# Windowed attention: 64x32 score tiles over plain keys, and 32x64 mixing tiles over moved values

### Which function is being tuned?

```python
def attn_layer(x, Wqkv, qs, ksc, Wo):
    q, k, v = split(shift_tokens(x) @ Wqkv)          # 16 heads of 64
    q, k = rotate(l2norm(q) * qs), rotate(l2norm(k) * ksc)
    # for each window of 32 queries: keys and values of its own window and the one before
    sim = jnp.einsum('bhwie,bhwje->bhwij', bq, bk2) * QK_SCALE     # i: 32 queries, j: 64 keys
    sim = jnp.where(mask, -jnp.finfo(sim.dtype).max, sim)
    attn = jax.nn.softmax(sim, -1)
    out = jnp.einsum('bhwij,bhwje->bhwie', attn, bv2)
    return merge_heads(out) @ Wo

for i in range(6):
    x = attn_layer(...) + x
    x = ffn_layer(shift_tokens(x), ...) + x      # layer norm, up, gelu gate, down
```

### Which lines change?

Scores: the keys lie plainly in `k_t` (a pair's two heads one above the other), and each head of a window is scored by its own matmul on 64 rows and 32 columns of the array. The first head of each pair goes to one bank of PSUM and the second to the other. The mask is added in the same tiles. VectorE's copy of the upper keys is gone; ScalarE copies all 128 partitions. Scores of a unit are no longer cut in two halves; their two signals come at the end.

Mixing: `band` and its transfers are gone. Each window mixes straight from `probs_t`, on 32 rows and 64 columns: once with its own values and once with the values of the window before, which lie in `v_before`, a copy of the values moved down by 32 partitions (one or two transfers a unit). Windows 0 and 1 are mixed first (`mix_early`), then windows 2 and 3 (`mix`). `probs_t` has two buffers.

```diff
-        k_bd = sb("k_bd", [P, SEQS, PAIRS, SIDES, WINDOW + TOKENS])
-        band = sb("band", [P, 2, TILE_WINDOWS + 1, HEADS * WINDOW])
+        k_t = sb("k_t", [P, SEQS, PAIRS, WINDOW + TOKENS])
...
         v_sb = sb("v_sb", [P, SEQS, TILES, INNER])
+        v_before = sb("v_before", [P, TILES, INNER])
         att_t = sb("att_t", [P, PAIRS, P])
...
-        probs_t = sb("probs_t", [P, 2, HEADS * WINDOW])
+        probs_t = sb("probs_t", [P, 2, 2, HEADS * WINDOW])
...
-            def spread_band(u):
+            def move_values(u):
                 layer, tile, seq = place_of(u)
-                at = u % 2
-                sp.wait_ge(probs_turned, u + 1)
+                slot = SEQS - 1 - seq
+                sp.wait_ge(v_ready, u + 1)
                 if u >= 2:
-                    sp.wait_ge(mixed, u - 1)
-                else:
-                    sp.wait_ge(zero_ready, ZEROED)
-                for w in range(TILE_WINDOWS):
-                    src = slice(w * WINDOW, (w + 1) * WINDOW)
-                    sp.dma_start(band[src, at, w, :], probs_t[src, 1, :]).then_inc(band_ready[at], 16)
-                    if u in SPLIT_BANDS:
-                        continue
-                    if w > 0:
-                        sp.dma_start(band[(w - 1) * WINDOW:w * WINDOW, at, w, :], probs_t[src, 0, :])\
-                          .then_inc(band_ready[at], 16)
-                    elif tile > 0:
-                        sp.dma_start(band[P - WINDOW:P, at, TILE_WINDOWS, :], probs_t[src, 0, :])\
-                          .then_inc(band_ready[at], 16)
+                    sp.wait_ge(mixed, 2 * (u - 1))
+                sp.dma_start(v_before[WINDOW:P, tile, :], v_sb[0:P - WINDOW, slot, tile, :]).then_inc(v_moved[tile], 16)
+                if tile > 0:
+                    sp.dma_start(v_before[0:WINDOW, tile, :], v_sb[P - WINDOW:P, slot, tile - 1, :])\
+                        .then_inc(v_moved[tile], 16)
             for u in range(UNITS):
-                spread_band(u)
+                move_values(u)
...
-            def scores(u, half):
+            def scores(u):
                 layer, tile, seq = place_of(u)
-                pe.wait_ge(qk_ready[0][half], u + 1)
-                pe.wait_ge(qk_ready[1][half], u + 1)
-                pe.wait_ge(upper_keys_ready[half], u + 1)
-                if u == 0 and half == 0:
+                for half in range(HALVES):
+                    pe.wait_ge(qk_ready[0][half], u + 1)
+                    pe.wait_ge(qk_ready[1][half], u + 1)
+                if u == 0:
                     pe.wait_ge(a_exped, 2 * A_ITEMS)
-                if half == 0:
-                    if u >= 2:
-                        pe.wait_ge(att_ready, u - 1)
-                    else:
-                        if u > 0:
-                            pe.wait_ge(lowered[0], u)
-                            pe.wait_ge(lowered[1], u)
-                if u == 0 and half == 0:
                     pe.wait_ge(mask_ready, MASK_STEPS)
-                mm(wide_ps[:, half * CHUNK:(half + 1) * CHUNK], spread_b[0:2 * WINDOW, :],
-                   mask_b[0:2 * WINDOW, 0 if tile == 0 else 1, :, :].rearrange("p h j -> p (h j)"),
-                   start=True, stop=False, skip_group_check=True)
-                for pair in range(half * CHUNK_PAIRS, (half + 1) * CHUNK_PAIRS):
+                if u >= 2:
+                    pe.wait_ge(att_ready, u - 1)
+                elif u > 0:
+                    pe.wait_ge(lowered[0], u)
+                    pe.wait_ge(lowered[1], u)
+                for w in range(TILE_WINDOWS):
+                    for side in range(SIDES):
+                        feats = slice(side * HEAD_DIM, (side + 1) * HEAD_DIM)
+                        mm(wide_ps[w * WINDOW:(w + 1) * WINDOW, side * CHUNK:(side + 1) * CHUNK],
+                           spread_b[feats, w * WINDOW:(w + 1) * WINDOW],
+                           mask_b[feats, 0 if tile == 0 else 1, :, :].rearrange("p h j -> p (h j)"),
+                           start=True, stop=False, skip_group_check=True)
+                for pair in range(PAIRS):
                     for w in range(TILE_WINDOWS):
                         at = tile * P + w * WINDOW
-                        last = mm(wide_ps[w * WINDOW:(w + 1) * WINDOW, pair * P:(pair + 1) * P],
-                                  q_t[:, u % 2, pair, w * WINDOW:(w + 1) * WINDOW],
-                                  k_bd[:, seq, pair, :, at:at + 2 * WINDOW],
-                                  start=False, stop=True, skip_group_check=True)
-                last.then_inc(scored[half], 1)
-            def mix(u):
+                        for side in range(SIDES):
+                            feats = slice(side * HEAD_DIM, (side + 1) * HEAD_DIM)
+                            to = side * CHUNK + pair * 2 * WINDOW
+                            last = mm(wide_ps[w * WINDOW:(w + 1) * WINDOW, to:to + 2 * WINDOW],
+                                      q_t[feats, u % 2, pair, w * WINDOW:(w + 1) * WINDOW],
+                                      k_t[feats, seq, pair, at:at + 2 * WINDOW],
+                                      start=False, stop=True, skip_group_check=True)
+                            if pair == PAIRS - 1 and w == TILE_WINDOWS - 1:
+                                last.then_inc(scored[side], 1)
+            def mix_windows(u, windows, done):
                 layer, tile, seq = place_of(u)
+                slot = SEQS - 1 - seq
+                for pair in range(PAIRS):
+                    for own in (True, False):
+                        for side in range(SIDES):
+                            for w in windows:
+                                if not own and tile == 0 and w == 0:
+                                    continue
+                                head = SIDES * pair + side
+                                keys = slice(w * WINDOW, (w + 1) * WINDOW)
+                                feats = slice(head * HEAD_DIM, (head + 1) * HEAD_DIM)
+                                values = v_sb[keys, slot, tile, feats] if own else v_before[keys, tile, feats]
+                                probs_of = (side * PAIRS + pair) * WINDOW
+                                to = w % 2 * CHUNK + (pair * 2 + w // 2) * WINDOW
+                                last = mm(wide_ps[side * HEAD_DIM:(side + 1) * HEAD_DIM, to:to + WINDOW], values,
+                                          probs_t[keys, u % 2, 1 if own else 0, probs_of:probs_of + WINDOW],
+                                          start=pair == 0 and own and w < 2, stop=False, skip_group_check=True)
+                                if pair == PAIRS - 1 and not own and side == SIDES - 1:
+                                    last.then_inc(done, 1)
+            def mix_early(u):
                 if u == 0:
                     pe.wait_ge(stream_ready, SEQS)
                     keep_busy(a_mix_at, 10)
-                pe.wait_ge(band_ready[u % 2], bands_ready(u))
                 pe.wait_ge(v_ready, u + 1)
+                pe.wait_ge(v_moved[u % 2], moves(u))
+                pe.wait_ge(probs_turned, u + 1)
                 if u < UNITS - 1:
                     pe.wait_ge(lowered[0], u + 2)
...
                     pe.wait_ge(lowered[0], min(u + 2, UNITS))
                     pe.wait_ge(lowered[1], min(u + 2, UNITS))
                     pe.wait_ge(att_ready, u)
-                for pair in range(PAIRS):
-                    for s in range(SIDES):
-                        head = SIDES * pair + s
-                        rows = slice(s * HEAD_DIM, (s + 1) * HEAD_DIM)
-                        feats = slice(head * HEAD_DIM, (head + 1) * HEAD_DIM)
-                        probs_of = slice(head * WINDOW, (head + 1) * WINDOW)
-                        last = mm(wide_ps[rows, pair * P:(pair + 1) * P], v_sb[:, SEQS - 1 - seq, tile, feats],
-                                  band[:, u % 2, 0:TILE_WINDOWS, probs_of], start=True, stop=tile == 0,
-                                  skip_group_check=True)
-                        if tile > 0:
-                            last = mm(wide_ps[rows, pair * P:pair * P + WINDOW], v_sb[:, SEQS - 1 - seq, tile - 1, feats],
-                                      band[:, u % 2, TILE_WINDOWS, probs_of], start=False, stop=True,
-                                      skip_group_check=True)
-                last.then_inc(mixed, 1)
+                mix_windows(u, (0, 1), mixed_early)
+            def mix(u):
+                pe.wait_ge(mixed_early, early_mixes(u))
+                mix_windows(u, (2, 3), mixed)
...
-                scores(step - 1, 0)
-                scores(step - 1, 1)
+                scores(step - 1)
                 ff_turn_back(step - 3)
                 ff_up(step - 3)
+                mix_early(step - 2)
+                turn_unit(step, 1, 1)
                 mix(step - 2)
-                turn_unit(step, 1, 1)
                 ff_down_of(step - 3)
                 project_v(step)
...
```

(116 more changed lines are left out.)

### What does the profiler show before the change?

One profiled execution on the slowest core, in us unless ns is written; L12 is line 12 of the kernel. 1 busy time (PEld: TensorE's weight loads), 2 busy tenths in 40 slices (PEclk: granted clock), 3 DMA queues, 4 the chain that ended last, 5 costly groups with the idle time before them and its releaser, 6 DMA issues.

```text
span 532.7 us, 13191 instructions; the slowest of 8 cores (529.3 to 532.7 us)
## 1 busy us (share of the span) xinstructions
PE 481.9 (90%) x4865; PEld 339.4 (64%) x4865; DVE 432.7 (81%) x678; ACT 334.1 (63%) x574; POOL 343.6 (64%) x408
## 2 busy tenths in 40 slices
PE   7899987889999999999999999999999999989885
PEld 4555544457666666676666666766767667658674
DVE  4888698877997889889978888898788888986623
ACT  3356535366866776677667767776777577665543
POOL 9101367975776877777877668776788677757201
PEclk9999998999999999999999999999999999998999
DMA  8600220110143041141410611312404110110120
GB/s 207 198 2 1 50 80 2 32 45 11 26 105 100 11 113 37 41 131 35 113 45 3 165 39 36 87 36 48 149 11 123 36 25 17 36 41 2 36 50 10
DMA packets 25006, 31.08 MB, mean 58 GB/s; under 512 B 4720, under 2 KB 15728, under 8 KB 24944
## 3 DMA queue, kind: packets, MB, share of 16 engines
q1 hardware_dynamic: 24176, 29.53, 21.3%
q10 hardware_dynamic: 768, 0.72, 0.6%
HBM read 18.18 MB, written 0.26 MB: 35 GB/s over the span
## 4 chain that ended last, share of the span: by engine, by line
POOL 33%; issue 29%; DVE 12%; PE 5%; ACT 4%; SPq 1%; POOLq 0%; DVEq 0%; DMA 0%; ACTq 0%
POOL area L1448 15%; POOL area L1462 7%; DVE area L1825 5%; DVE area L1806 3%; POOL area L1456 2%; PE quad L648 2%; ACT ff_xn L1207 2%; POOL ff_rstd L1349 2%; DVE sumsq L1791 1%; POOL ff_var L1470 1%; POOL newton_b L1419 1%; POOL rnorm L1423 1%; POOL newton_a L1417 1%; POOL bounded L1404 1%; ACT guess L1126 1%
## 5 line engine op out<-in xcount | busy, mean ns | idle before, releaser
L1448 POOL TENSOR_TENSOR area<-area 128x1024 f32<-128x1024 f32 x48 | 113.6, 2366 | 42.5 <-DVE area L1825 40.8
L648 PE MATMUL quad<-w_qkv_sb,shifted 128*128 128x512 f32 x192 | 92.2, 604 | 2.7 <-DVE area L1825 1.5
L1456 POOL TENSOR_TENSOR area<-area,rnorm 128x1024 f32<-128x1024 f32 x48 | 91.5, 1908 | 3.3
L696 PEld LDWEIGHTS rest<-ident_f,area 128*128 128x128 f32 x384 | 43.9, 141 | 40.0 <-issue 27.0
L696 PE MATMUL rest<-ident_f,area 128*128 128x128 f32 x384 | 60.4, 280 | 7.0 <-ACT area L1140 2.3
L1462 POOL TENSOR_TENSOR area<-area,row_inv 128x1024 f32<-128x1024 f32 x24 | 45.7, 1902 | 30.2 <-DVE row_inv L1870 30.2
L1110 ACT ACTIVATE area<-quad 128x1024 f32<-128x1024 f32 x48 | 49.2, 1024 | 19.1 <-PE quad L648 18.6
L1791 DVE TENSOR_REDUCE sumsq<-area 128x16 f32<-128x1024 f32 x48 | 58.1, 1215 | 3.2 <-ACT area L1110 0.6
L1806 DVE TENSOR_TENSOR area<-quad,table 128x1024 f32<-128x1024 f32 x48 | 58.5, 1220 | 0.8 <-ACT area L1110 0.2
L758 PE MATMUL rest<-band,v_sb 128*64 128x128 f32 x768 | 57.6, 283 | 1.5 <-DMA band<-probs_t 1.5
L1825 DVE TENSOR_TENSOR area<-quad,table 128x1024 f32<-128x1024 f32 x48 | 58.3, 1215 | 0.1
(11 more groups left out here) (143 smaller groups left out, 902.1 us busy)
## 6 DMA issues: line engine op xcount, KB each, us to landing
band<-probs_t SPq DMA_DIRECT2D x170, 64.0 KB, 2.0
w_qkv_sb<-in_w_qkv SPq DMA_DIRECT2D x18, 512.0 KB, 7.9
w_o_sb<-in_w_o SPq DMA_DIRECT2D x6, 512.0 KB, 6.4
w_sb<-in_w SPq DMA_DIRECT2D x6, 341.0 KB, 6.7
w_sb<-in_w SPq DMA_DIRECT2D x6, 192.0 KB, 6.3
scales_sb<-in_scales SPq DMA_DIRECT2D x6, 128.0 KB, 5.3
band<-probs_t ACTq DMA_DIRECT2D x10, 64.0 KB, 2.2
area<-in_qk_pad SPq DMA_DIRECT2D x2, 256.0 KB, 4.6
```

The costliest lines, as they stand in the source:

```text
L648: last = mm(unit_ps[side][:, i * CHUNK:(i + 1) * CHUNK], shifted[:, seq, tile * P:(tile + 1) * P], w_qkv_sb[:, layer % 2, at:at + CHUNK], ...
L696: last = mm(turn_ps[:, i * P:(i + 1) * P], rotated[:, u % 2, side, at:at + P], ident_f[:, :], start=True, stop=True, is_transpose=True)
L1448: tt(rotated[:, u % 2, side, :], rotated[:, u % 2, side, :], by_sin[:, side, :], ALU.add)\
L1456: tt(unit, unit, rnorm[:, side, :].unsqueeze(2).broadcast_to([P, HEADS, HEAD_DIM]), ALU.mult)\
```

### How long did it take before?

| | before |
|---|---|
| median of 3 runs | 534.77 us (532.68 to 536.85) |
| span of the profiled execution, slowest core (core 2) | 532.7 us |
| spans of all cores | 529.3 to 532.7 us |
| busy: TensorE matmul / weight load | 481.9 / 339.4 us |
| busy: VectorE / ScalarE / GpSimd | 432.7 / 334.1 / 343.6 us |
| granted TensorE clock, mean of core 2 | 0.991 |

### What happened to the run time?

Change in run time: +36.3%.

| | before | after |
|---|---|---|
| median of 4 executions | 534.15 us (532.68 to 536.85) | 729.86 us (726.28 to 738.47) |
| ratio | | 1.3625, 95% interval 1.3555 to 1.3695 |
| profiled execution, slowest core | 532.7 us | 727.8 us |
| granted TensorE clock of that core | 0.991 | 0.815 |
| TensorE matmul busy | 481.9 us (90%) | 614.9 us (84%) |

The change costs 195.7 us. The page of the kernel after, against the earlier trace rows: the busy line, the granted clock by slices of the span (tenths of full speed), and the two mixing groups. Columns of a group: busy and mean ns of one, then idle before it. The last line is the clock's row of the page before.

A forecast was written before the change was run, and what follows sets the result against it. TensorE, busy for 90% of the span, was taken as the bound. 24 units times 1.4 us is 34, less 3 for the end, less some 6 of slack: 534.8 + 25 = 560 us, range 512 to 622.

The forecast's parts named there:

- What a weight load and matmul cost in the mixing: Mixing on TensorE: 15 ns a pair likeliest, between 10 and 23; mixing then takes 3.6 us a unit (+1.25).
- What it costs in the scores: Score matmuls on TensorE: 15 ns a pair, so 1.9 us a unit plus about 0.25 for masks (-0.55).
- The wait ahead of the scores: All scores stand behind ScalarE's 595 ns copy of the last query half, which the first half covered: +0.5 us a unit.
- The wait behind the scores: VectorE's first row maximum comes only after the last score: about +0.2 us a unit beyond what faster scores return.
- The end and the slack: Whole kernel: the end gains some 3 us, and slack absorbs some 6 us of the added time.
- What the change takes off other queues: VectorE loses key copies but isn't the bound; the band's transfers go, but mixing waited only 1.5 us for them.

### Why was the prediction wrong?

It forecast 560 us, with 622 at the most; the kernel took 729.9 against 534.2 before. The main cause is the granted TensorE clock, for which the forecast had no term: it took the clock for full throughout. It stood at 0.99 over the span before and at 0.82 after, on the slowest core: 270 of 728 us ran at 1.2 GHz instead of 2.4. Two units in the middle of that core's span kept the clock and took 21.3 us. The mean of 16 units was 26.2 us, and 17.9 before. The 4.9 us from 21.3 to 26.2, times 24 units, are 118 of the 196 us. This is an estimate and rather a low one, as both units mix a second tile, the longer work (such units took 18.3 us before). The other 3.0 to 3.4 us a unit are the longer mixing and the waits, where the forecast had 1.4.

**What a weight load and matmul cost in the mixing: right at full clock.** The forecast took 15 ns for the small tiles, between an estimate of 10 and the 23 that narrow matmuls take in the kernel before. Measured at full clock: 14.6 ns (eight in 0.117 us), whether 32 or 64 columns are streamed. The Trainium skill, "TensorEngine Tiling (Array Packing)", Instruction Overhead, advises "Don't take tiling factor from a dimension that's already small"; that doubling the columns was free here agrees with it. At half clock the same pair costs 26.6 ns. So the mixing took 6.35 us a unit where 3.6 were forecast and 2.45 were spent before. Even at full clock it took 4.5 and 4.7 us in the two units that kept it, though their 256 pairs are 3.7 us at 14.6 ns: pauses of 0.2 and 0.5 us stood in it, and the distances around its two halves are longer.

**What it costs in the scores: too high.** 15 ns were forecast. The 128 score matmuls take 1.46 us from first start to last end; less one matmul's own 0.22 that is 9.8 ns each. The gain was real, and the waits took it back. (For a pair of the wide score matmuls before, the forecast read 34 ns, with the last one's own length in it. By their starts it is 26 ns; the sum doesn't use it.)

**The wait ahead of the scores: sized too low.** +0.5 us was forecast for standing behind ScalarE's copy of the last half of the queries; 1.36 us of idle time came. ScalarE first finishes its projection's copy. In its timeline of the kernel after:

```profile
382.46 1.02 ACT L1114 ACTIVATE area<-quad 128x1024 f32<-128x1024 f32 x1
383.38 0.59 ACT L1145 ACTIVATE area<-rest 128x512 f32<-128x512 f32 x1
```

The scores start at 384.18, just behind it. ScalarE had the same two copies in this order before, and the first half of the scores (313.61 to 314.94) covered them:

```profile
313.32 1.03 ACT L1110 ACTIVATE area<-quad 128x1024 f32<-128x1024 f32 x1
314.24 0.59 ACT L1140 ACTIVATE area<-rest 128x512 f32<-128x512 f32 x1
```

Waiting for all four halves ahead of the first score exposed both.

**The wait behind the scores: sized too low.** +0.2 us was forecast beyond what the faster scores return; idle time ahead of the feed-forward's turn back grew from 0.33 to 1.42 us a unit (1.18 in most), and the faster scores turned into that wait. VectorE's row maximum, which its list has ahead of the feed-forward's scaling, starts only behind the last score:

```profile
385.87 0.69 DVE L1808 TENSOR_REDUCE row_max<-rest 128x8 f32<-128x512 f32 x1 [1.14 <-PE rest L715]
386.48 0.40 DVE L1864 TENSOR_SCALAR ff_xs<-rest,ff_mean_var,ff_rstd 128x128 f32<-128x128 f32 x1
```

With the scores of the change alone, the kernel took 595.7 us, 60 more than before.

**The end and the slack: no gain.** The forecast took off 3 us for the end and 6 us that slack would absorb. From the start of the last scores to the end of the span the slowest core took 38.0 us before and 50.9 after, 20.5 of them at half clock against 2.3. In the middle of the span a unit took 8.3 us longer on average, and no run shows a slack that took 6 us off.

**The clock: the step that was missing.** Two things lower it, and the runs tell them apart.
- The mixing itself. With only the mixing changed the kernel took 654.1 us at a clock of 0.89 to 0.91, with none of the new waits around the scores. With each of those matmuls streaming 64 columns instead of 32, so that it also writes into its neighbour's columns, and nothing else changed, it took 607.4 us at 0.96 to 0.98, and the clock fell 11 times on the eight cores instead of 123. A pair costs 14.6 ns in both kernels, and by the profile TensorE is as busy in both. Pauses within the mixing can add to it but aren't needed: 62 of the 123 falls had none over 0.15 us in the mixing before them.
- The idle time around the scores. With only the scores changed the clock was 0.94; with idle matmuls in those waits it was 0.97 to 0.99, the clock fell 11 times instead of 96, and the kernel was 15.4 us faster.

In the whole change the two work together. Of 122 falls on the eight cores, 90 stood ahead of the mixing, most of them right behind the waits. With the old mixing behind the same waits the clock was back after 3.5 us on average; with the new mixing it took 12.9 us. That the small matmuls are what holds it down there fits this, and no run isolates it.

What comes next pays for it: the value projection grew from 1.72 to 3.02 us a unit and the down projection from 0.67 to 1.36 although nothing in them changed.

**The halves nearly add up.** 118.5 us for the mixing alone and 60.1 us for the scores alone make 179 of the 196. The rest is what only the two together cost. In the whole change, filling the waits with idle matmuls brought the time only from 730 to 699 us, since the clock then fell in the mixing (81 of 112 falls); so taking away the idle time cures the smaller part. Idle matmuls put between those of the mixing brought some 795 us and no clock, and each trip from the small tiles to the whole array and back cost 0.22 us beyond the work.

**What the change takes off other queues: no gain was forecast.** VectorE's busy time fell from 432.7 to 401.1 us and the transfers of the band went. The kernel got no shorter, which agrees; no run takes either away alone.

**Left open:** what the pauses of 0.2 to 2.8 us within the mixing wait for (10 us in all on the slowest core with the mixing alone; before, one wait for a transfer). The trace points at the fetching of instructions. Packets of the first instruction queue grew from 39 before to 76 with the mixing alone and 89 with the whole change. With the mixing alone, all 96 pauses that were counted on the eight cores ended 1.2 to 1.6 us after such a packet had landed, where about 5% of moments taken at random lie so. That these packets cause the pauses was not tried.

### What carries over to other kernels?

Where TensorE is the bound, a change that cuts streamed columns and multiplies weight loads has to be priced at both clocks: here TensorE was busy by the records and lost the clock all the same, and much of the loss landed on the next groups. Read the granted clock by windows, and compare one unchanged matmul group behind the changed one, before judging a pair's cost. And before merging the waits of two halves into one, look what the first half used to cover on the other engines.

### What did the runs show of the hardware?

- With weights reloaded for each matmul, four tiles of 32x64 take 14.6 ns a pair for 32 and for 64 streamed float32 columns, and eight tiles of 64x32 take 9.8 ns with 64 columns.
- At half clock the pair takes 26.6 ns, 1.8 times as long.
- Streaming twice the columns in as many matmuls made a kernel 47 us faster, with the clock rising from 0.90 to 0.97.
- With the scores changed alone, TensorE stood idle for 1.3, 1.2 and 0.6 us around them in each unit, and the clock fell to half behind these waits, 96 times on eight cores. In the kernel before, with 0.3 and 0.6 us, it didn't fall in the middle of the span.
- Going from the small tiles to the whole array and back cost 0.22 us beyond the work.
